# The loop over whole turns of chunks moves ahead of the last turn, which begins at a computed chunk

**Trace summary.** How to read it: one execution, slowest core, us unless ns; L and a number is a source line. 1 busy time by engine, 2 the same in 40 slices (tenths; PEclk the granted TensorE clock), 3 DMA queues, 4 the chain that set the end, 5 groups by cost and what they waited for, 6 DMA issues and landing times. The chain is left out here.

```text
span 759.4 us, 16918 instructions
## 1 busy us (share of the span) xinstructions
PE 590.0 (78%) x5236; PEld 373.7 (49%) x5256; DVE 469.8 (62%) x765; ACT 388.9 (51%) x924; POOL 294.7 (39%) x325
## 2 busy tenths in 40 slices
PE   3588826687688688677636978999998759999995
PEld 1455513343344344222225755555557638888884
DVE  5167775587688688400076777777773446666665
ACT  1255514475577477567711125656562236666662
POOL 4557629100000000000004464444443138888882
PEclk9599967798999899899976998999999779999998
DMA  5563208340442243123230000000000045556540
GB/s 118 127 181 89 84 27 201 116 117 25 116 130 70 73 127 118 28 61 85 64 69 1 0 1 1 1 1 1 2 1 1 1 165 186 171 175 185 165 134 28
DMA packets 50139, 61.70 MB, mean 81 GB/s; under 512 B 15696, under 2 KB 43930, under 8 KB 50090
## 3 DMA queue, kind: packets, MB, share of 16 engines
q1 hardware_dynamic: 47658, 57.56, 25.9%
q0 software_dynamic: 1952, 2.74, 1.7%
q10 hardware_dynamic: 480, 0.79, 0.4%
HBM read 54.04 MB, written 6.93 MB: 80 GB/s over the span
## 5 line engine op out<-in xcount | busy, mean ns | idle before, releaser
L281 DVE TENSOR_REDUCE mx<-ps 128x8 f32<-128x1008 f32 x160 | 186.3, 1205 | 74.8 <-PE ps L264 74.8
L1028 ACT ACTIVATE probs<-ps 126x512 f32<-126x512 f32 x320 | 171.7, 595 | 104.5 <-PE ps L945 100.2
L957 PE MATMUL ps<-probs,v_two 126*18 126x256 f32 x1152 | 94.4, 401 | 23.4 <-ACT probs L1028 23.3
L1737 POOL TENSOR_TENSOR scaled<-silu,c_rows 128x512 f32<-128x512 f32 x64 | 82.8, 1296 | 35.4 <-DMA c_rows<-expert_weight_scratch 18.0
L945 PE MATMUL ps<-q_all,k_two 64*126 64x256 bf16 x576 | 64.3, 309 | 38.0 <-DMA v_two<-v_scratch 22.1
L1402 POOL TENSOR_TENSOR pn<-pw,recips 128x1024 f32<-128x1024 f32 x32 | 60.6, 1894 | 64.5 <-DVE recips L1431 64.5
L1377 ACT ACTIVATE pw<-ps,neg_m 128x256 f32<-128x256 f32 x128 | 59.0, 473 | 48.5 <-DVE neg_m L1417 48.5
L251 POOL DMA_DIRECT2D q_all<-neg_p x12 | 6.5, 549 | 188.2 <-DVE neg_p L311 188.2
L945 PEld LDWEIGHTS ps<-q_all,k_two 64*126 64x126 bf16 x576 | 29.2, 138 | 85.1 <-ACT probs L1028 47.3
L1700 ACT ACTIVATE silu<-ps 128x512 f32<-128x512 f32 x64 | 38.3, 599 | 51.1 <-PE ps L1464 46.8
L1756 DVE TENSOR_TENSOR ps<-scaled,ps 128x512 f32<-128x512 f32 x64 | 44.6, 696 | 31.1 <-POOL scaled L1737 31.1
(11 more groups left out here) (236 smaller groups left out, 1107.0 us busy)
## 6 DMA issues: line engine op xcount, KB each, us to landing
c_rows<-expert_weight_scratch SPq DMA_DIRECT2D x32, 512.0 KB, 3.9
k_two<-k_scratch SPq DMA_DIRECT2D x36, 252.0 KB
k_one<-k_scratch SPq DMA_DIRECT2D x27, 252.0 KB, 2.7
v_two<-v_scratch SPq DMA_DIRECT2D x36, 141.8 KB
w_raw<-in_W_up SPq DMA_DIRECT2D x32, 128.0 KB, 3.0
k_scratch<-k_out SPq DMA_DIRECT2D x10, 252.0 KB, 2.1
w_raw<-in_W_down SPq DMA_DIRECT2D x32, 64.0 KB, 3.2
v_scratch<-vv SPq DMA_DIRECT2D x11, 141.8 KB
```

What stands on the lines that cost most here:

```text
L281: nc.vector.tensor_reduce(mx[:, s, :, 2 * g:2 * g + 2, :].rearrange("p a n t -> p a (n t)"), ps[:, b:b + 2, 0:4 * KC].rearrange("p b (n k) ...
L957: last = nc.tensor.matmul(ps[32 * j:32 * j + VW, AC, QB * (g % 2):QB * (g % 2) + QB], v_tile(slice(v, v + VW)), probs[:, g % 2, j, :], sta ...
L1028: nc.scalar.activation(probs[:, g % 2, 2 * b:2 * b + 2, :].rearrange("k h q -> k (h q)"), ps[0:KC, s2_bank(stage, g, b), :], ACT.Exp).then ...
L1737: nc.gpsimd.tensor_tensor(scaled[:, n, :], silu[:, n, :], c_rows[:, s, 512 * n:512 * n + 512], ALU.mult).then_inc(scaled_ready, 1)
```

**Starting point.**

| What | Value |
|---|---|
| median of three runs | 763.9 us (762.66 to 764.37) |
| profiled execution | 761.24 us, span 759.4 us |
| TensorE matmul busy | 590.0 us, 78% of the span |
| VectorE busy | 469.8 us, 62% |
| ScalarE busy | 388.9 us, 51% |
| GpSimd busy | 294.7 us, 39% |
| loads of k_two (stages 1 to 4) | 36 |
| loads of k_one (stages 1 to 3) | 27 |

**Task.**

```python
q, k, v = proj(x, Wq, bq), proj(ctx, Wk, bk), proj(ctx, Wv, bv)
scores = where(mask == 0, -1e9, q @ k.T / sqrt(8))
x = x + tanh(g) * (softmax(scores) @ v @ Wo + bo)
```

**Patch.** Before, the first turn was written out with chunk 0 as a constant, and a loop over the further turns followed behind a test of m. Now the loop over whole turns comes first, behind the same test, and the last turn follows it, with its first chunk `base` in a register. VectorE works out `base` in four small operations while it makes the list, and each engine loads it beside n and m, once in each of the two blocks (GpSimd in the first alone).

```diff
-def each_chunk(eng, m, body):
+def each_chunk(eng, m, base, body):
     def pairs(first):
         with eng.Fori(0, PAIRS) as pair:
             c = pair * 2 + first
             with eng.If(c < m):
                 body(c, 0)
                 with eng.If(c + 1 < m):
                     body(c + 1, 1)
-    pairs(0)
     with eng.If(m > 2 * PAIRS):
-        with eng.Fori(1, TURNS) as turn:
-            with eng.If(turn * (2 * PAIRS) < m):
+        with eng.Fori(0, TURNS - 1) as turn:
+            with eng.If((turn + 1) * (2 * PAIRS) < m):
                 pairs(turn * (2 * PAIRS))
+    pairs(base)
...
+                    own(nc.vector.tensor_scalar(turns[:, 0:1], ps[0:1, 3, 0:1], -1.0, None, ALU.add))
+                    own(nc.vector.tensor_scalar(turns[:, 1:TURNS],
+                                                const[0:1, C_IOTA + 2 * PAIRS:C_IOTA + 2 * PAIRS * TURNS:2 * PAIRS],
+                                                turns[:, 0:1], float(2 * PAIRS), ALU.is_lt, ALU.mult))
+                    own(nc.vector.tensor_reduce(turns[:, TURNS:TURNS + 1], turns[:, 1:TURNS], X, ALU.add))
+                    own(nc.vector.tensor_copy(chunk_list[0:1, NCE + 2:NCE + 3], turns[:, TURNS:TURNS + 1]))
                     nc.vector.engine_nop().then_inc(list_ready, 1)
...
+                    base = eng.value_load(chunk_list[0:1, NCE + 2:NCE + 3], min_val=0, max_val=2 * PAIRS * (TURNS - 1))
...
-                        each_chunk(pe, m, body)
+                        each_chunk(pe, m, base, body)
```

More of the change, by code:

```diff
@@ L325, in build @@
                 onehot = sb("onehot", [NC, NC], F32, ph)
+                turns = sb("turns", [1, TURNS + 1], F32, ph)
                 consts_in, x_in, wq_in, mask_in, late_in = (sem(n) for n in
@@ L370, in counts @@
                     m = eng.value_load(chunk_list[0:1, NCE + 1:NCE + 2], min_val=0, max_val=NC - 1)
-                    return n, m
+                    base = eng.value_load(chunk_list[0:1, NCE + 2:NCE + 3], min_val=0, max_val=2 * PAIRS * (TURNS - 1))
+                    return n, m, base
                 def kbank(s, b):
@@ L457, in keep_k @@
                                               ).then_inc(last_copied, 1)
-                    _, m = counts(pool)
+                    _, m, base = counts(pool)
                     pool.wait_ge(bias_cleared, 3)
@@ L483, in body @@
                         keep_k(c + 1, 1 - s)
-                    each_chunk(pool, m, body)
+                    each_chunk(pool, m, base, body)
                     pool.wait_ge(max_rows_ready, 1)
@@ L515, in _ @@
                                      qext[:, :].unsqueeze(1).broadcast_to([EXT, NP, S])).then_inc(q_written, 16)
-                    n, m = counts(sp)
+                    n, m, base = counts(sp)
                     for s in range(2):
@@ L568, in body @@
                         store_k(c + 1, 1 - s)
-                    each_chunk(sp, m, body)
+                    each_chunk(sp, m, base, body)
                     sp.wait_ge(max_rows_ready, 1)
@@ L629, in _ @@
                                                 ).then_inc(q_parts_ready, 1)
-                    n, m = counts(dve)
+                    n, m, base = counts(dve)
                     open_stage(dve, own, 0)
-                    each_chunk(dve, m, lambda c, s: reduce_scores(dve, 0, c, s))
+                    each_chunk(dve, m, base, lambda c, s: reduce_scores(dve, 0, c, s))
                     reduce_scores(dve, 0, m, 2)
@@ L687, in take_v @@
                         last.then_inc(v_ready, 1)
-                    _, m = counts(act)
+                    _, m, base = counts(act)
                     for c in range(2):
@@ L713, in body @@
                             high(c + 2, s, b)
-                    each_chunk(act, m, body)
+                    each_chunk(act, m, base, body)
                     act.wait_ge(late_in, 48)
@@ L742, in _ @@
                                          start=True, stop=True).then_inc(q_in_psum, 1)
-                    n, m = counts(pe)
+                    n, m, base = counts(pe)
                     pe.wait_ge(w_in, 48)
@@ L837, in _ @@
                     m = sp.value_load(chunk_list[0:1, NCE + 1:NCE + 2], min_val=0, max_val=NC - 1)
+                    base = sp.value_load(chunk_list[0:1, NCE + 2:NCE + 3], min_val=0, max_val=2 * PAIRS * (TURNS - 1))
                     def load_k(dst, c, z):
@@ L931, in _ @@
                     m = pe.value_load(chunk_list[0:1, NCE + 1:NCE + 2], min_val=0, max_val=NC - 1)
+                    base = pe.value_load(chunk_list[0:1, NCE + 2:NCE + 3], min_val=0, max_val=2 * PAIRS * (TURNS - 1))
                     pe.wait_ge(zeros_ready, 1)
@@ L1015, in _ @@
                     m = act.value_load(chunk_list[0:1, NCE + 1:NCE + 2], min_val=0, max_val=NC - 1)
+                    base = act.value_load(chunk_list[0:1, NCE + 2:NCE + 3], min_val=0, max_val=2 * PAIRS * (TURNS - 1))
                     act.sem_inc(stage_sems[1]["s2_free"], S2_START)
@@ L1049, in _ @@
                     m = dve.value_load(chunk_list[0:1, NCE + 1:NCE + 2], min_val=0, max_val=NC - 1)
+                    base = dve.value_load(chunk_list[0:1, NCE + 2:NCE + 3], min_val=0, max_val=2 * PAIRS * (TURNS - 1))
                     nc.vector.memset(zeros[:, :], 0.0).then_inc(zeros_ready, 1)
@@ L1054, in _ @@
                             reduce_scores(dve, stage, 0, 1)
-                        each_chunk(dve, m, lambda c, s: reduce_scores(dve, stage, c + 1, s))
+                        each_chunk(dve, m, base, lambda c, s: reduce_scores(dve, stage, c + 1, s))
                         close_stage(dve, own, stage)
```

**Estimate beforehand.** At stage 1's end the chain VectorE maximum, TensorE transpose, VectorE negation was taken to set the pace. 763.9 - 13.5 (jumps, clock) + 4.5 (heads) + 2.5 (start, loads) = 757.4; predicted 757.5 us, 8 in 10 between 751.5 and 763.5.

**After the run.** Change in run time: +0.5%.

The change made the kernel slower. Over 20 runs of each the median rose from 761.78 to 765.12 us, a ratio of 1.005 (95% interval 1.0027 to 1.0074). Neither measurement is near the forecast 757.5.

The account below looks back on a forecast made before the run.

Parts of the forecast that it names:

- the order's gain: Stage ends and heads: moving the unused-turns jump saves 13.5 us and pays back 4.5 us, 9 us net.
- The 2.5 us for the machinery: Kernel start and second block: 2 us for four VectorE steps and a SyncE register load, 0.5 us for another load.
- 3.5 us for each of stages 1 to 3, 10.5 in all: Ends of stages 1 to 3: TensorE no longer jumps over unfetched code before the transpose, saving 3.5 us each.
- The clock given back behind the pauses: After the pauses in stages 1 to 3: TensorE keeps its higher clock, saving 1 us per stage, 3 us.
- The jump's return at the heads: Stage heads: TensorE's 3.5 us jump hides in its v_two wait except about 1.3 us; 4 us plus perhaps 0.5.
- The start and the loads: Kernel start: VectorE steps and SyncE's register load cost 2 us; the second block's load 0.5 us.
- The extra load in the second block: Second block: one more register load there costs 0.5 us.
- SyncE's loads: Kernel start: three register loads in 4.65 us between list and first chunk load, so one more costs 1.5 us at most.
- The strongest way to slower: Four stage heads: SyncE also pays 3.5 us each, clock gives nothing back: 769.9 us; chance of slower by over 0.2% 0.15.

**Why the prediction was wrong.**

The prediction had the kernel 0.8% faster, at 757.5 us, from the 763.9 of three runs (over 20 runs the kernel before is at 761.78). The change has two parts, and it took the first, the order, to be worth 9 us (10.5 of pauses and 3 of clock gained, 4.5 paid back at the heads, where the stages begin and the jump now stands) and the second, the computed first chunk, to cost 2.5. Measured, **the order alone, with the loop ahead but the last turn still beginning at the constant 0, gains 0.32% (759.3 against 762.8 us, ratio 0.9968, 0.9947 to 0.999), and the machinery for the computed first chunk alone (four VectorE steps, a third register load on each engine, the register in the loops), with the old order, costs 0.44% (765.1 against 762.8 us, ratio 1.0044, 1.0018 to 1.0069). The cost of that machinery is the main cause of the slower kernel; the order's gain is too small to pay for it.** The step of the prediction that failed is the order's gain: 9 us forecast, 2.4 measured (0.8 to 4.0). The 2.5 us for the machinery lie within what it measured, 3.4 us (1.4 to 5.3). The two parts together make +0.12%, and the change measured beside them +0.13%; in its first 20 runs it was +0.5% (1.0027 to 1.0074), so its own size stays unsure. Taking only the arithmetic in the loops out of the change still left it at 1.0019 (1.0 to 1.0039), above the order alone, so most of the cost lies in the steps and loads.

- "3.5 us for each of stages 1 to 3, 10.5 in all" was read from the end of stage 1 and carried over to the two others. The reading of the pause as a jump over unused code was right: without the loop over further turns the pause was gone and the kernel took 756.6 instead of 762.8 us. But the end of stage 2 had no such pause. Timeline of the kernel before, there:

```profile
246.82 0.19 DVE L288 TENSOR_TENSOR run_max<-run_max,mx 128x32 f32<-128x32 f32 x1
...
247.33 0.39 PE L296 MATMUL ps<-const,run_max 128*16 128x128 f32 x2 [0.30 <-DVE run_max L288]
```

  From the last maximum to the transpose it took 3.71, 0.51 and 3.48 us in stages 1 to 3 before, and 0.25, 0.24 and 0.25 after: 7.0 us gained, not 10.5.
- The clock given back behind the pauses was put at 3 us. The stretch from the transpose to the zeros of the next stage (the weights of zeros with which TensorE opens it) went from 8.52, 7.86 and 8.45 us to 7.80, 7.86 and 6.93: 2.2 us, close.
- The jump's return at the heads was put at 4.5 us, some 1.3 at each of three heads and 0.5 at the fourth. From the zeros to the first scores the heads of stages 1 to 4 grew by 0.67, 2.75, 0.05 and 1.27 us, 4.7 in all. That the sums agree is luck: one test of m took 4.28 us and the others at most 0.43, so only the 2.75 goes with a dear jump. The heads of stages 1 and 4 grew by 0.60 and 0.68 us also in the kernel without the loop over further turns, which has no such jump.
- What was left out of the sum is stage 0. Its code also stands behind the jump now, and it grew from 62.18 to 65.21 us in the change (67.41 in its second trace) and to 64.58 with the order alone, while the machinery alone left it at 62.10. In its first chunk TensorE stops amid a group of score matmuls, here in the timeline of the kernel after:

```profile
43.41 0.23 PE L263 MATMUL ps<-k_out,q_all 64*128 64x126 bf16 x1
44.83 0.39 PE L263 MATMUL ps<-k_out,q_all 64*128 64x126 bf16 x7 [1.19 <-issue]
```

  Such a stop of 0.38 to 1.52 us is in all five traces of kernels with the new order and in none of the other three. So is one chunk, or two, that takes 8.0 to 8.2 us instead of 6.5. In the change's trace TensorE ran that chunk at the lower clock: the granted clock was 0.53 between 68.2 and 71.8 us, and the projection of the values took 0.63 us at 68.25 and 0.48 at 75.73. With the order alone the stop (0.89 us) and the longer chunk (8.03 instead of 6.5) come to the 2.4 us that stage 0 grew. That the stop is a fetch of code is argued, not shown.
- So the order's net gain shrinks from the forecast 9 us to the measured 2.4 (0.32% of 762.8). In the one trace of the order alone the same terms are 6.8 us gained at the ends and 2.2 behind them, 5.0 paid at the heads of stages 2 to 4 (3.86 of it at stage 2, where one test of m took 5.41 us) and 2.4 in stage 0: 1.6 us, within the interval of the timed runs. The head of stage 1 is left out: further on in stage 1 TensorE waits for a load of v_two, and in all eight traces that wait ends 34.2 to 35.4 us after the transpose of stage 0, whether the head took 14.1 us or 16.0.
- The start and the loads were put at 2.5 us; the machinery alone measured 3.4 (0.44% of 762.8). Most of what the traces show of it is at the start. The first chunk load came 0.77 us later in the change. The first scores of stage 0 stood at 41.3 to 42.6 us in the five traces with the third register load and at 39.8 to 40.9 in the three without, 1.9 us apart in the mean. With the machinery alone they came 1.57 us later than before at the same granted clock (0.67 between 20 and 46 us), so it does not take a lower clock. Where the rest of the 3.4 us lies stays open.
- The extra load in the second block put the zeros of stage 1 at 10.27 us behind the transpose instead of 9.64; the wait in stage 1 takes that up. SyncE's loads were miscounted: between the list and its first chunk load it had two before, not three. The arithmetic was overlooked: the register work for c takes 88 ns instead of 41 in TensorE's sequencer, 25 times, though taking it out gave no gain that could be measured. The added instructions may also move the code behind them; with the machinery alone the two dear tests of m stayed where they were, at 3.31 us each, so the cost does not lie in these.
- The strongest way to slower was said to be SyncE paying 3.5 us for its own jump at each head. It did not happen: SyncE's tests took 57 to 58 ns each. The kernel got slower by another way.

The Trainium skill, in "Runtime: NRT & Kernel Launch", section "Instruction fetch mechanics", says that a taken branch to code outside the small window already fetched makes the engine fetch it before it can go on. The traces agree as far as they go: the same test takes about 0.36 us at some places and 3.3 to 5.4 us at others.

**What to carry to other kernels.**

A pause that is read at one place is counted only at the places where it is seen: the same line had the jump for 0.36 us in three of five stages, and one look at the branch's own record gives them all. A jump that is moved is paid again in its new place, so look at what stands there, the first pass through the new code included. What makes the move possible, a value worked out at the start and held in a register, is priced like the rest: here it cost 3.4 us where the move brought 2.4. And a delay counts only if nothing later waits anyway: what the head of stage 1 lost was taken up by a wait for a load further on.

**What was not expected of the hardware.**

One compare-and-branch of TensorE took 0.33 to 0.43 us at most places and 3.31 to 5.41 us at a few, while on ScalarE, SyncE, VectorE and GpSimd it took 45 to 83 ns. A delay of under a microsecond at the start can grow: with the steps and loads but no arithmetic the first scores came at 42.31 us against 40.23 with the order alone, though SyncE's first load was only 0.70 us later (19.46 against 18.76). Between 20 and 46 us the granted clock was 0.61 there and 0.74 with the order alone, so more of that stretch ran at 1.2 GHz instead of 2.4. With the same clock (0.67) in both, the kernel with the machinery alone was still 1.57 us behind the kernel before at its first scores (42.46 against 40.89), for a first load 0.78 us later (19.55 against 18.77).
